# Matrix product with residual and layer norm: loads of odd tiles issued by GpSimd on semaphores of their own

## The edit

In groups 1 to 14 the eight tiles with odd number are loaded by GpSimd with its own `dma_start`, behind the same wait on `lo_made`, and signal new semaphores `odd_loaded`, for which ScalarE waits in those groups. SyncE loads the even tiles there, and all tiles of the first and the last group.

```diff
--- before.py
+++ after.py
@@ -108,6 +108,7 @@
         consts_then_rows = sem("consts_then_rows")
         x_loaded = [sem(f"x_loaded{i}") for i in range(2)]
         tile_loaded = [sem(f"tile_loaded{s}") for s in range(RING)]
+        odd_loaded = {s: sem(f"odd_loaded{s}") for s in range(1, RING, 2)}
         chunk_loaded = [[sem(f"chunk_loaded{s}_{c}") for c in range(CHUNKS)] for s in range(RING)]
         h_made = sem("h_made")
         h_hi_made = sem("h_hi_made")
@@ -157,16 +158,17 @@
                     sp.wait_ge(lo_made, k - RING + 1)
                 load(0, k)
 
-            def later_group(g):
+            def later_group(g, ks):
                 for k in range(TPG):
-                    sp.wait_ge(lo_made, made_after(g, k - RING))
-                    load(g, k)
+                    if k in ks:
+                        sp.wait_ge(lo_made, made_after(g, k - RING))
+                        load(g, k)
                     if k == STORE_AFTER:
                         store(g - 1)
 
             with sp.Fori(1, GROUPS - 1) as g:
-                later_group(g)
-            later_group(GROUPS - 1)
+                later_group(g, range(0, TPG, 2))
+            later_group(GROUPS - 1, range(TPG))
             store(GROUPS - 1, 0, BLOCKS // 2)
             store(GROUPS - 1, BLOCKS // 2, BLOCKS)
             sp.wait_ge(consts_then_rows, CONSTS + 16 * (GROUPS + 1))
@@ -182,6 +184,9 @@
                     if is_fine(chunks):
 
                         act.wait_ge(chunk_loaded[slot][chunks.start], 16 * (k // RING + 1))
+                    elif slot in odd_loaded and not isinstance(g, int):
+
+                        act.wait_ge(odd_loaded[slot], ((g - 1) * LAPS + (k // RING + 1)) * 16)
                     else:
 
                         act.wait_ge(tile_loaded[slot], (g * LAPS + (k // RING + 1)) * 16)
@@ -224,6 +229,14 @@
                 pool.wait_ge(h_hi_made, k + 1)
                 pool.tensor_tensor(h_lo[:, cs], h_full[:, k % 2], h_hi[:, cs].bitcast(F32),
                                    ALU.subtract).then_inc(h_lo_made, 1)
+
+            def odd_tiles(g):
+                for k in range(1, TPG, 2):
+                    pool.wait_ge(lo_made, made_after(g, k - RING))
+                    pool.dma_start(raw[:, k % RING], adj[g * TPG + k]).then_inc(odd_loaded[k % RING], 16)
+
+            with pool.Fori(1, GROUPS - 1) as g:
+                odd_tiles(g)
 
         @block.vector
         def _(vec):
```

## The computation

```python
def reference(x, adj, L0_gnn_W):          # x 8192x128, adj 8192x8192, W 128, all float32
    y = x + adj @ (x * L0_gnn_W)
    m = jnp.mean(y, axis=-1, keepdims=True)
    v = jnp.var(y, axis=-1, keepdims=True)
    return (y - m) / jnp.sqrt(v + 1e-5)
```

## Baseline

| | |
|---|---|
| time, median of 3 runs | 786.59 us (783.86 to 790.01) |
| the profiled execution: span | 787.3 us |
| PE busy | 744.0 us, 95% |
| VectorE (DVE) busy | 670.2 us, 85% |
| ScalarE (ACT) busy | 519.4 us, 66% |
| GpSimd (POOL) busy | 40.8 us, 5%, all in the first group |
| DMA | 277.08 MB, 352 GB/s over the span; packets of queue q1 took 94.8% of 16 engines' span |
| chain that ended last | DMA raw<-adj_l 43%, DVE a_lo 22%, ACT a_hi 12% |

### Profiler output for the unedited kernel

One profiled execution on the slowest core, in us unless ns is written; L12 is line 12 of the kernel. 1 busy time (PEld: TensorE's weight loads), 2 busy tenths in 40 slices (PEclk: granted clock), 3 DMA queues, 4 the chain that ended last, 5 costly groups with the idle time before them and its releaser, 6 DMA issues.

```text
span 787.3 us, 9414 instructions
## 1 busy us (share of the span) xinstructions
PE 744.0 (95%) x3136; PEld 572.2 (73%) x3136; DVE 670.2 (85%) x640; ACT 519.4 (66%) x354; POOL 40.8 (5%) x20
## 2 busy tenths in 40 slices
PE   4889999999999999999999999999999999999996
PEld 3556777777887777777777877777777777777784
DVE  5998978989897897978879897897978878888996
ACT  5666666666766666666666666766666666666884
POOL 4663000000000000000000000000000000000000
PEclk9999999999999999999999999999999999999999
DMA  8999999999999999999999999999999999999993
GB/s 341 343 326 348 347 375 349 349 381 352 411 371 349 372 340 377 349 362 343 351 363 359 364 349 364 359 355 362 351 378 350 332 376 339 375 345 338 368 383 131
DMA packets 48824, 277.08 MB, mean 352 GB/s; under 512 B 5424, under 2 KB 5936, under 8 KB 18096
## 3 DMA queue, kind: packets, MB, share of 16 engines
q1 hardware_dynamic: 48816, 276.98, 94.8%
HBM read 272.76 MB, written 4.19 MB: 352 GB/s over the span
## 4 chain that ended last, share of the span: by engine, by line
DMA 43%; DVE 28%; ACT 12%; issue 9%; PE 6%; SPq 1%; DVEq 0%; ACTq 0%
DMA raw<-adj_l 43%; DVE a_lo L236 22%; ACT a_hi L188 12%; PE sums L343 2%; DVE h_full L297 2%; PE sums L337 2%; PE sums L339 2%; DVE z L243 1%; DVE stats L253 1%; DVE stats L247 0%; SPq L139 0%; DVE gap L257 0%; DVE o_sb L288 0%; DVE gap L262 0%; DVE newton L278 0%
## 5 line engine op out<-in xcount | busy, mean ns | idle before, releaser
L236 DVE TENSOR_TENSOR a_lo<-raw,a_hi 128x2048 fp32r<-128x2048 f32 (+1 forms) x304 | 588.0, 1954 | 98.8 <-ACT a_hi L188 96.7
L188 ACT ACTIVATE a_hi<-raw 128x2048 fp32r<-128x2048 f32 (+1 forms) x304 | 499.1, 1647 | 209.8 <-DMA raw<-adj_l 192.7
L337 PE MATMUL sums<-a_hi,h_hi 128*128 128x512 f32 x1024 | 405.7, 396 | 13.7 <-ACT a_hi L188 13.4
L339 PE MATMUL sums<-a_hi,h_lo 128*128 128x512 f32 x1024 | 400.3, 391 | 0.0
L343 PE MATMUL sums<-a_lo,h_hi 128*128 128x512 f32 x1024 | 295.3, 402 | 22.0 <-DVE a_lo L236 21.1
L343 PEld LDWEIGHTS sums<-a_lo,h_hi 128*128 128x128 f32 x1024 | 183.3, 188 | 97.5 <-DVE a_lo L236 64.2
L337 PEld LDWEIGHTS sums<-a_hi,h_hi 128*128 128x128 f32 x1024 | 192.7, 188 | 67.9 <-ACT a_hi L188 11.5
L339 PEld LDWEIGHTS sums<-a_hi,h_lo 128*128 128x128 f32 x1024 | 192.9, 188 | 39.6
L225 POOL TENSOR_TENSOR h_lo<-h_full,h_hi 128x512 fp32r<-128x512 f32 x16 | 40.6, 2538 | 26.9 <-ACT h_hi L203 26.9
L297 DVE TENSOR_TENSOR h_full<-x_sb,w_sb 128x512 f32<-128x512 f32 x16 | 26.2, 1639 | 8.0 <-DMA ident_sb<-ident_l 5.5
L203 ACT ACTIVATE h_hi<-h_full 128x512 fp32r<-128x512 f32 x16 | 10.1, 631 | 23.9 <-DVE h_full L297 23.9
(11 more groups left out here) (14 smaller groups left out, 22.6 us busy)
## 6 DMA issues: line engine op xcount, KB each, us to landing
raw<-adj_l SPq DMA_DIRECT2D x240, 1024.0 KB, 7.1
raw<-adj_l SPq DMA_DIRECT2D x64, 256.0 KB, 6.9
x_sb<-x_l SPq DMA_DIRECT2D x16, 256.0 KB, 4.7
out_l<-o_sb SPq DMA_DIRECT2D x15, 256.0 KB, 7.6
out_l<-o_sb SPq DMA_DIRECT2D x2, 128.0 KB, 1.7
w_sb<-w_l SPq DMA_DIRECT2D x1, 64.0 KB, 3.1
ident_sb<-ident_l SPq DMA_DIRECT2D x1, 64.0 KB, 3.8
```

Source lines behind the costliest of these rows:

```text
L188: act.activation(a_hi[:, slot, chunks], raw[:, slot, chunks], ACT.Copy).then_inc(hi_made, 1)
L236: vec.tensor_tensor(a_lo[:, slot, chunks], raw[:, slot, chunks], a_hi[:, slot, chunks].bitcast(F32), ALU.subtract).then_inc(lo_made, 1)
L337: pe.matmul(sums[:, bank], h_hi[:, k * CHUNKS + c], a_hi[:, slot, c], start=(k == 0 and c == 0), stop=False)
L339: pe.matmul(sums[:, bank], h_lo[:, k * CHUNKS + c], a_hi[:, slot, c], start=False, stop=False)
```

## Expected

The prediction took DMA transfers to bound the middle groups at 2.93 of 2.96 us a tile, with later issue mostly hidden. Bunching of 0.03 us a tile added 7 us to 787, giving 794 us, 8 times in 10 between 768 and 825.

## On the chip

The edit cost 3.1% of the run time.

The changed kernel takes 812.46 us (median of 4 runs, 807.70 to 822.98) against 785.23 us: 1.0313 times the time before, 95% interval 1.0218 to 1.0409. The profiled execution took 807.7 us, span 805.9 us; it is the fastest of the four, so the profile shows 18.6 us of loss beside the 27 us between the medians.

The account below looks back on a forecast made before the run.

Parts of the forecast that it names:

- The DMA transfers set the pace: Middle groups: DMA engines busy 0.96 to 0.97; a tile's transfer takes 2.93 of its 2.96 us, TensorE close behind.
- GpSimd has nothing else to do there: Middle groups: GpSimd, taking over 112 loads on a second queue, was held to be otherwise idle; no cost was given.
- An issue 1 us later mostly eats that queueing: Odd loads: later issue uses up some 1.7 us of queueing in the 7.1 us median landing; transfers stay at 2.93 us.
- my estimate: GpSimd's issue of a load, which no row prices, was put at 1 us more than SyncE's, three of SyncE's 0.333 us.
- The two queues share the bandwidth and bunch the tiles: Even and next odd tile share bandwidth and land close together: 0.03 us a tile, 7 us over 224 tiles.
- The range: Kernel time between 768 and 825 us, 8 times in 10.
- 56 us for a delay of 1 us that nothing hides: Upper side of the range: 56 laps of an odd slot would add 56 us were the 1 us not hidden at all.
- the 5.4 us of the fastest landing: Least time from a load's issue to landing, set against the 7.1 us median to get some 1.7 us of queueing.
- its saved 0.333 us a load: Half of SyncE's issues go away, 0.333 us each; they were said to lie beside the transfers.
- The way to the other side: A second queue fills the 4% DMA idle gaps, giving back 26 us, 761 us; faster by over 1% had chance 0.27.

## Review

### Why the prediction was right in direction and too small in size

**The main cause, stated outright.** The changed kernel is 3.1% slower (812.46 against 785.23 us), and about half of it is the later issue of the odd loads. GpSimd starts a load 0.65 us after VectorE has freed the slot, SyncE 0.18 us. With SyncE alone issuing, but its odd loads held back to 0.64 us by idle waits, the kernel took 802.81 us against 785.79, 1.7% (1.1 to 2.2).

The other 1.4% (0.3 to 2.5) has two parts that no run took apart. One is a late start. GpSimd is still making `h_lo` when its first load, tile 17, is due, and issues it 5.00 us after the slot is free. Group 1 takes 50.5 to 52.7 us in the six kernels in which loads wait for GpSimd and 46.3 to 49.3 us in the five others; that is some 4 us, 0.5%. The rest, about 0.9% and by the intervals anything from nothing to 2%, is what can be put down to the second queue. Two variants of the changed kernel, the store issued later and the even loads held back too, lost 3.7% (3.1 to 4.4) and 3.3% (2.7 to 4.0). With GpSimd issuing all loads, late start included, the kernel lost 1.5% (1.1 to 2.0). So a cost of the second queue is likely, but it is a difference and not shown by itself. A second queue is not needed for such a loss either: with SyncE issuing everything and GpSimd only passing on the word for odd tiles, it was 2.8% (2.3 to 3.3), there with ten stray delays of GpSimd, 2.3 us or longer each.

**"The DMA transfers set the pace": right, but it says nothing of a load that comes late.** Before, the DMA engines were busy 0.96 of the time, and I read that as a queue that is always full. SyncE mostly waits for free slots, and the moment at which a slot comes free sets when its next load starts. A slot's loop is issue (0.18 us), landing (7.11) and 4.58 us until VectorE's subtract has ended, of which ScalarE's copy and the subtract themselves take 4.21. The sum, 11.87 us, is four tile periods whatever the limit, so it doesn't tell how much slack is in it; how much of a delay is taken up only the change showed. After the change the engines are busy 0.93 of the time, while packets as such move no slower (a mean of 350 ns for an 8 KB packet before, 347 after). From tile 32 to 231 the engines idle 0.21 us a tile instead of 0.11 and are busy 2.81 instead of 2.85, which makes the 0.06 us a tile.

**"GpSimd has nothing else to do there": wrong for group 1.** In the kernel before, GpSimd's last `h_lo` runs from 65.35 to 67.96 us, and tile 17's slot is free at 62.91. This term stood at nothing in the prediction. It is the 4 us above.

**"An issue 1 us later mostly eats that queueing": the term that was too small.** The issue came 0.47 us later, half my estimate, and even of that only 0.26 us was hidden in the landing. The odd load landed in 6.85 instead of 7.11 us, the slot's loop grew by 0.24 us, 0.06 us a tile, 12.5 us over groups 2 to 14. I had priced this term at nothing. With SyncE's odd loads held back by 0.46 us only 0.13 us came back (6.98 us), and the even loads, which were not held back, landed 0.22 us later (7.33). The step fits a delay that all loads share: with GpSimd issuing every load, 0.49 us later, landing fell from 7.11 to 6.70 us and the loop grew by 0.08 us. For every second load it fails, and landings come in pairs: gaps of 3.00 and 2.92 us become 2.67 and 3.36 us, and with SyncE's odd loads held back 2.62 and 3.44 us. In the changed kernel the time from landing to the end of the subtract grew for even tiles, from 4.58 to 4.81 us, and hardly for odd ones (4.57 to 4.60): an even tile lands soon after an odd one and waits for the engines. That this pairing is the reason is my reading; a kernel that delays all loads alike on one hardware queue was not run.

**"The two queues share the bandwidth and bunch the tiles": right in kind, size open.** I gave 0.03 us a tile, 7 us, 0.9%. By difference the second queue costs about as much, with an interval from nothing to 2%. The spread of a load's time to landing is wider with GpSimd in play. Its 10% and 90% points are 5.09 and 8.59 us in the changed kernel and 5.10 and 8.86 with the store issued later; with one queue they are 6.03 and 8.25 with odd loads held back and 5.26 and 7.77 with GpSimd alone. With ScalarE issuing odd loads beside SyncE, 0.17 us after the slot was free, they are 5.97 and 8.18, no wider than with one queue and odd loads held back. So the wide spread is not the mark of two queues as such. That kernel lost 2.6% (2.1 to 3.0) without late issue and without late start, but ScalarE also stopped for its waits there.

**The range.** The measured time lies in it, but partly by luck: its upper end was set by 56 us for a delay of 1 us that nothing hides, and the delay was 0.47 us. Nor is the 5.4 us of the fastest landing before a landing without queueing: after the change some took 4.8 us.

The Trainium skill, "DMA: Bandwidth & Descriptors", section "Issuing engines are not separate DMA queues", says that DMAs from SyncE, ScalarE and GpSimd all run on the same 16 engines and interleave, and that several issuers save only sequencer time. The trace agrees: throughput did not rise with a second queue (360 to 352 GB/s), and SyncE waited for free slots 481.6 of 600 us before the change, so that its saved 0.333 us a load bought nothing. The Trainium skill, "DMA: Bandwidth & Descriptors", section "Queues, rings and completion order", has each engine take turns between its queues packet by packet. No run here shows the turns themselves.

**The way to the other side**, a second queue that fills the idle 4% of the DMA engines, did not come about: the idle share grew from 4 to 7%.

**Two other stories.** The per-tile steps suggested that the store, now ahead of load 15, cost 8 us. Issued later, but still 0.2 us ahead of that load, it gave nothing back (3.7% above before), and moving it ahead in the kernel before gave 0.9963 (0.9917 to 1.0010). So with one queue this falls; with two queues the old order was not run. And VectorE was not slowed by GpSimd's work: 2292 ns a subtract in both kernels.

The profiled executions alone would mislead. The changed kernel's was its fastest run (span 805.9 us), that of SyncE with odd loads held back one of its slowest (802.4 us), and their loops are equal at 12.11 us. With the odd loads held back by 0.13 us only, the times show 0.2% (-0.1 to 0.5), but the one profiled execution took 800.21 us with a loop of 12.04. The split between the causes therefore rests on the timed runs, but for the late start, which is read from eleven traces.

### What to carry to other kernels

Busy DMA engines do not mean that a later issue is free. Take the time from slot free to issue, from issue to landing, and from landing to the slot's release, and look which of them shrinks when another grows; their sum alone is always the ring's length times the tile period. In this kernel 0.47 us on every second load cost 1.7%, and a steady 0.49 us on all of them lengthened the tile period by 0.02 us. A second queue on busy DMA engines brought no bandwidth. Before you move an issue to another engine, check that the old issuer is on the path, that the new one starts as fast, and that it is free when its first load is due.

### What the runs showed of the hardware that was not expected

- GpSimd's load instruction starts 0.65 us after the subtract that frees the slot has ended, 0.49 us of it right before the instruction; SyncE's starts after 0.17 us, ScalarE's too. The instruction itself takes 527 against 333 ns.
- A further wait for a count already reached costs SyncE about 0.03 us: four moved the issue by 0.135 us, fourteen by 0.45 us.
- A subtract of 128x64 on GpSimd takes 323 ns, but ten of 112 took 2.3 to 6.7 us; as a ruler for a short delay it is unsafe.
- GpSimd's load instructions can go out late without a reason in sight: two of 224 by 3.3 us where it issued all of them.
- Delays do not add up simply: 0.46 us more on half of the loads cost 1.7%; 0.49 us on all of them (on another kind of queue, late start included) 1.5%.
